# Second cross-attention of a fused transformer kernel: one preparation block instead of two, queries in quarters

## What was changed

The two preparation blocks become one, written out without loops. Wk is centred in the FFN's loop, one of its two row chunks per turn, by DVE. The queries are computed in four quarters of two row tiles; quarters 0 and 2 use banks 4 to 7, quarters 1 and 3 banks 0 to 3, and products of the keys' side stand between them. Row statistics and norms are done for three sets of four tiles (before, the loop also ran them on turns whose results nobody used). The product with `KB` is made per row tile, into four bands of 32 partitions of one bank. Some memsets move from DVE to GpSimd and that of the spare end of `qT` is gone; `Cx` is made after `Cp`. `Marks`, already in the file, counts an engine's steps by name without turns.

```diff
+        biased, centred = c.sem("l0f_biased", ctx), c.sem("l0f_centred", ctx)
+        Wk, mean = c.w["L1_xattn_Wk"], sb("l0f_mean", [P, 2])
...
+                ve.wait_ge(c.loaded["L1_xattn_Wk"], 16)
...
+                    rows = Wk[:, bass.ds(i, 1), :].rearrange("p o n -> p (o n)")
+                    nc.vector.tensor_reduce(mean[:, 0:1], rows, AX_X, ALU.add).then_inc(centred, 1)
+                    ve.wait_ge(centred, 3 * i + 1)
+                    nc.vector.tensor_scalar(mean[:, 1:2], mean[:, 0:1], 1.0 / INNER, None, ALU.mult).then_inc(centred, 1)
+                    ve.wait_ge(centred, 3 * i + 2)
+                    nc.vector.tensor_scalar(rows, rows, mean[:, 1:2], None, ALU.subtract).then_inc(centred, 1)
                     ve.wait_ge(biased, 2 * (i + 1))
                     ve.wait_ge(pe.sem, pe.after("out", i))
...
+def prepare_l1(c, s):
...
+        xn, xn2 = [c.xn, sb("l1p_xn1", [P, HT, D])], [sb(f"l1p_xn2{h}", [P, HT, D]) for h in range(2)]
+        xnT = [sb(f"l1p_xnT{h}", [P, KC, HN]) for h in range(2)]
+        NQ = NT // 2
...
+        qn = [sb(f"l1p_qn{n}", [P, 2, INNER]) for n in range(2)]
+        qbT = [sb(f"l1p_qbT{h}", [P, P]) for h in range(2)]
...
+        q_bank = lambda n: 0 if n % 2 else 4
+        q_tile = lambda n, j: c.PS[:, q_bank(n) + 2 * j:q_bank(n) + 2 * j + 2, 0:384]
...
+                nc.gpsimd.memset(s.KB[:, :], 0.0).then_inc(pool.sem, 1)
+                nc.gpsimd.memset(xl[:, :], 1.0).then_inc(pool.sem, 1)
+                rows_root("20")
+                nc.gpsimd.memset(s.kvl[:, :, NB:NB + TB], 0.0).then_inc(pool.sem, 1)
+                nc.gpsimd.memset(s.VL[:, :], 0.0).then_inc(pool.sem, 1)
+                root("lmv", lmv[:, 1:2], lrs[:, 0:1], lrs[:, 1:2], "lve")
+                rows_root("11")
+                rows_root("21")
+                queries_root(0)
+                root("lvar", lvar[:, :], rl[:, 0:1], rl[:, 1:2], "rve")
+                for n in range(1, NQ):
+                    queries_root(n)
...
+                def queries_stats(n):
+                    ve.wait_ge(pe.sem, pe.at[f"q{n}"])
+                    for j in range(2):
+                        for a in range(2):
+                            op = nc.vector.bn_stats(qst[n][:, j, a, :], q_tile(n, j)[:, a, :])
+                    done(op)
+                    ve.wait_ge(dve.sem, dve.at[f"st{n}"])
+                    for j in range(2):
+                        op = nc.vector.bn_aggr(qmv[n][:, j, :], qst[n][:, j, :, :].rearrange("p a n -> p (a n)"))
+                    done(op)
+
+                def queries_norm(n):
+                    ve.wait_ge(pool.sem, pool.at[f"qrs{n}"])
+                    done(nc.vector.scalar_tensor_tensor(out=shift[n][:, :], in0=qmv[n][:, 1, 0:1], scalar=-1.0, in1=qrs[n][:, 3:4],
+                                                        op0=ALU.mult, op1=ALU.mult))
+                    if n >= 2:
+                        ve.wait_ge(pe.sem, pe.at[f"T{n - 2}_2"])
+                    done(nc.vector.tensor_scalar(qn[n % 2][:, 0, :].rearrange("p (a n) -> p a n", a=2), q_tile(n, 0),
+                                                 qmv[n][:, 0, 0:1], qrs[n][:, 2:3], ALU.subtract, ALU.mult))
+
+                def turned_out(n):
+                    for p in range(2):
+                        ve.wait_ge(pe.sem, pe.at[f"T{n}_{p // 2}"])
+                        op = nc.vector.tensor_scalar(s.qT[:, p, n * 2 * P:(n + 1) * 2 * P], B[q_bank(n) + p // 2][:, (p % 2) * D:(p % 2 + 1) * D],
+                                                     c.col("L1_xattn_q_g", p), c.col("L1_xattn_q_b", p), ALU.mult, ALU.add)
+                    done(op)
...
+                stats("20", lambda t: xn[0][:, t, :])
+                ve.wait_ge(pool.sem, pool.at["KB"])
...
+                done(nc.vector.bn_stats(lst[:, :], cl[:, :]))
+                ve.wait_ge(dve.sem, dve.at["lst"])
+                done(nc.vector.bn_aggr(lmv[:, :], lst[:, :]))
+                ve.wait_ge(pe.sem, pe.at["WkT"])
+                done(nc.vector.tensor_copy(WkcT[:, :, :].rearrange("p (b a) c -> p b (a c)", a=2), c.PS[:, 0:3, :]))
+                scaled("20", lambda t: xn[0][:, t, :], lambda t: xn2[0][:, t, :])
+                ve.wait_ge(pool.sem, pool.at["lrs"])
+                done(nc.vector.tensor_scalar(half_x(xl[:, :]), cl[:, :].rearrange("p (m e) -> p m e", m=KC), lmv[:, 0:1], lrs[:, 1:2],
+                                             ALU.subtract, ALU.mult))
+                ve.wait_ge(dve.sem, dve.at["WkcT"])
...
+                    op = nc.vector.tensor_scalar(s.Wkg[:, p, :], WkcT[:, p, :], kg8[:, p:p + 1], None, ALU.mult)
+                done(op)
+                stats("11", lambda t: c.X[:, HT + t, :])
+                scaled("11", lambda t: c.X[:, HT + t, :], lambda t: xn[1][:, t, :])
+                ve.wait_ge(act.sem, act.at["Cp"])
...
+                done(nc.vector.scalar_tensor_tensor(out=s.Cx[:, 1, XW:XW + P], in0=B[3][:, D + P:2 * D], scalar=1.0 / INNER, in1=tab_g[:, P:D],
+                                                    op0=ALU.mult, op1=ALU.mult))
+                ve.wait_ge(pe.sem, pe.at["bias"])
+                done(nc.vector.tensor_copy(s.Cx[:, :, P:P + 1], B[7][:, 0:KC].unsqueeze(2)))
+                rows_in(0)
+                for m in range(KC):
+                    nc.vector.tensor_scalar(xlgT[:, m, :], B[6][:, m * NB:(m + 1) * NB], c.col("L1_xattn_tab_g", m), None, ALU.mult)
+                    op = nc.vector.tensor_scalar(xlT[:, m, :], B[6][:, m * NB:(m + 1) * NB], c.col("L1_xattn_tab_g", m),
+                                                 c.col("L1_xattn_tab_b", m), ALU.mult, ALU.add)
+                done(op)
+                ve.wait_ge(dve.sem, dve.at["1norm1"])
+                stats("21", lambda t: xn[1][:, t, :])
+                scaled("21", lambda t: xn[1][:, t, :], lambda t: xn2[1][:, t, :])
+                queries_stats(0)
+                ve.wait_ge(pe.sem, pe.at["lvar"])
+                done(nc.vector.tensor_tensor_reduce(junkl[:, :], B[0][0:NB, 0:D + 1], xl[:, 0:D + 1], 1.0, 0.0, ALU.mult, ALU.add, lvar[:, :]))
+                queries_norm(0)
+                queries_stats(1)
+                turned_out(0)
+                ve.wait_ge(pe.sem, pe.at["rlT"])
+                done(nc.vector.tensor_tensor(s.kvl[:, :, 0:NB], xlT[:, :, :], bc(B[7][:, 0:NB], 1, KC), ALU.mult))
+                queries_norm(1)
+                rows_in(1)
+                turned_out(1)
+                queries_stats(2)
+                bias_out(0)
+                queries_norm(2)
+                bias_turned(0)
+                queries_stats(3)
+                queries_norm(3)
+                turned_out(2)
+                turned_out(3)
+                bias_out(1)
+                bias_turned(1)
...
+                def rows(h):
+                    for t in T:
+                        for k in range(KC):
+                            mm = nc.tensor.transpose(B[4 + k][:, t * P:(t + 1) * P], xn2[h][:, t, k * P:(k + 1) * P], c.ident())
+                    done(mm)
+
+                def queries(n, tiles):
+                    for j in tiles:
+                        t = (2 * n + j) % HT
+                        for a in range(2):
+                            for k in range(KC):
+                                mm = nc.tensor.matmul(q_tile(n, j)[:, a, :], xnT[n // 2][:, k, t * P:(t + 1) * P],
+                                                      c.w["L1_xattn_Wq"][:, k, a * 384:(a + 1) * 384], start=(k == 0), stop=(k == KC - 1))
+                    done(mm)
+
+                def turn(n):
+                    te.wait_ge(dve.sem, dve.at[f"qn{n}"])
+                    te.wait_ge(act.sem, act.at[f"qn{n}"])
+                    for b in range(3):
+                        for p in (2 * b, 2 * b + 1):
+                            for j in range(2):
+                                mm = nc.tensor.transpose(B[q_bank(n) + b][:, (p % 2) * D + j * P:(p % 2) * D + (j + 1) * P],
+                                                         qn[n % 2][:, j, p * P:(p + 1) * P], c.ident())
+                        done(mm)
+
+                def bias(h):
+                    te.wait_ge(dve.sem, dve.at[f"eT{2 * h + 1}"])
+                    te.wait_ge(act.sem, act.at[f"eT{2 * h + 1}"])
+                    for p in range(PAIRS):
+                        for t in T:
+                            mm = nc.tensor.matmul(qb_bank(h)[t * S:(t + 1) * S, 0:P], s.KB[:, p * S:(p + 1) * S],
+                                                  s.qT[:, p, h * HN + t * P:h * HN + (t + 1) * P], start=(p == 0), stop=(p == PAIRS - 1))
+                    done(mm)
+
+                def bias_T(h):
+                    te.wait_ge(dve.sem, dve.at[f"qb{h}"])
+                    done(nc.tensor.transpose(qb_bank(h)[:, P:2 * P], qbT[h][:, :], c.ident()))
+
                 for p in range(PAIRS):
                     for k in range(KC):
...
+                done(mm)
+                te.wait_ge(dve.sem, dve.at["xln"])
```

(200 more changed lines are left out.)

137 lines of the change are left out of this document (removed).

## What the kernel has to compute

```python
def _L1_xattn_ref(x, tab_x, tab_g, tab_b, vid_g, vid_b, Wq, Wk, Wv, q_g, q_b, k_g, k_b, Wo, bo):
    # HEADS = 12, DHEAD = 64, INNER = 768, DIM = CTX = 256
    kv_in = layernorm(tab_x, tab_g, tab_b)
    q = layernorm(layernorm(x, vid_g, vid_b) @ Wq, q_g, q_b)
    k = layernorm(kv_in @ Wk, k_g, k_b)
    v = kv_in @ Wv
    q, k, v = (split(q) * scale, split(k), split(v))
    attn = softmax(einsum('bhid,bhjd->bhij', q, k))
    out = einsum('bhij,bhjd->bhid', attn, v)
    return out.transpose(0, 2, 1, 3).reshape(x.shape[0], x.shape[1], INNER) @ Wo + bo

x = x + _L0_ffn_ref(_layernorm(x, axis=-1), ...)
x = x + _L1_xattn_ref(_layernorm(x, axis=-1), ctx_1024, ...)
```

## The kernel as it stood

| what | value |
| --- | --- |
| time, median of 3 runs | 1314.71 us (1314.35 to 1315.2) |
| profiled execution, its own time | 1313.5 us |
| its span | 1311.7 us |
| PE busy over the span | 1080.2 us (82%) |
| DVE busy over the span | 602.1 us (46%) |
| the two preparation blocks (first DMA issue at 486.96, last copy of the query bias at 589.01) | about 102 us |

### One profiled run, no edit

One profiled execution on the slowest core, in us unless ns is written; L12 is line 12 of the kernel. 1 busy time (PEld: TensorE's weight loads), 2 busy tenths in 40 slices (PEclk: granted clock), 3 DMA queues, 4 the chain that ended last, 5 costly groups with the idle time before them and its releaser, 6 DMA issues. The chain is left out here.

```text
span 1311.7 us, 21934 instructions
## 1 busy us (share of the span) xinstructions
PE 1080.2 (82%) x7994; PEld 774.9 (59%) x7994; DVE 602.1 (46%) x1562; ACT 395.0 (30%) x1019; POOL 213.2 (16%) x311
## 2 busy tenths in 40 slices
PE   6989999987566975766899999999982957989997
PEld 3557676664444553434677677777762755555664
DVE  3247666663542123452654555555545643232222
ACT  0144444552231210113433433444331323112221
POOL 5992000001212100111311111211101000000000
PEclk9799999997685997886999999999996957998999
DMA  7011111233000000002110110011014000000001
GB/s 210 17 47 50 50 48 41 59 104 97 0 0 0 0 1 3 1 0 80 46 49 1 49 49 23 26 48 37 1 34 137 1 5 1 0 0 0 1 0 32
DMA packets 48292, 44.31 MB, mean 34 GB/s; under 512 B 13713, under 2 KB 41529, under 8 KB 47961
## 3 DMA queue, kind: packets, MB, share of 16 engines
q1 hardware_dynamic: 44010, 43.26, 11.1%
q10 hardware_dynamic: 4208, 0.12, 0.2%
HBM read 35.80 MB, written 2.33 MB: 29 GB/s over the span
## 5 line engine op out<-in xcount | busy, mean ns | idle before, releaser
L1787 PE MATMUL banks<-l_probsT,l_xh 128*128 128x384 f32 x256 | 88.3, 488 | 5.6 <-DVE l_probsT L2080 5.6
L1763 PE MATMUL banks<-l_kvT,l_QT 128*128 128x257 f32 x384 | 92.3, 390 | 0.0
L1763 PEld LDWEIGHTS banks<-l_kvT,l_QT 128*128 128x128 f32 x384 | 70.9, 191 | 12.5 <-issue 0.2
L2012 DVE CUSTOM_DVE_ANT_0 l_sco<-banks,l_rkB 128x257 f32<-128x257 f32 x96 | 35.7, 423 | 83.3 <-PE banks L1763 83.3
L610 PE MATMUL banks<-l_ctxT,L_xattn_Wk_sb 128*128 128x256 f32 x256 | 65.2, 398 | 7.4 <-DVE l_v L856 5.4
L1787 PEld LDWEIGHTS banks<-l_probsT,l_xh 128*128 128x128 f32 x256 | 46.2, 190 | 32.1 <-issue 3.7
L618 PE MATMUL banks<-L_xattn_Wv_sb,l_ctxT 128*128 128x256 f32 x256 | 61.9, 385 | 1.9 <-ACTq L47 1.9
L2701 PE MATMUL banks<-mo_xnT,moe_W_sb 128*128 128x512 f32 x128 | 59.7, 613 | 2.3 <-DVE mo_xnT L2771 2.3
L762 ACT ACTIVATE l_probs<-banks,l_nmax 128x257 f32<-128x257 f32 x128 | 59.2, 482 | 2.7 <-DVE l_nmax L852 2.7
L2783 DVE SCALAR_TENSOR_TENSOR cross_space<-banks,mo_G,cross_space 128x512 f32 x32 | 22.6, 747 | 80.9 <-PE banks L2723 80.9
L610 PEld LDWEIGHTS banks<-l_ctxT,L_xattn_Wk_sb 128*128 128x128 f32 x256 | 47.0, 193 | 18.9 <-DVE l_v L856 7.6
(11 more groups left out here) (445 smaller groups left out, 2172.2 us busy)
## 6 DMA issues: line engine op xcount, KB each, us to landing
l_ctxT<-in_ctxT SPq DMA_DIRECT2D x32, 257.0 KB, 2.7
l_ck<-in_ctx SPq DMA_DIRECT2D x32, 256.0 KB, 3.4
moe_W_sb<-in_moe_W SPq DMA_DIRECT2D x2, 2048.0 KB, 12.2
l_qTt<-l_qT SPq DMA_DIRECT2D x8, 384.0 KB, 3.6
L_attn_w_sb<-in_L_attn_w SPq DMA_DIRECT2D x3, 768.0 KB, 7.0
l_qt<-l_space SPq DMA_DIRECT2D x8, 256.0 KB, 2.4
x_sb<-in_x SPq DMA_DIRECT2D x1, 1024.0 KB, 6.4
W<-in_cols SPq DMA_DIRECT2D x1, 1024.0 KB, 11.4
```

Source lines behind the costliest of these rows:

```text
L1763: mm = nc.tensor.matmul(B[3 + g][:, 0:KEYS], QT[u % 2][:, k, j, 4 * g:4 * g + 4, :].rearrange("p h q -> p (h q)"), kvT[:, j, k, :], start= ...
L1787: mm = nc.tensor.matmul(B[6 + m][:, 0:384], xh[:, n % TB, h, m * XW:m * XW + P], probsT[:, h, :], start=(h == 0), stop=(h == 1))
L2012: op = nc.vector.tensor_tensor_reduce(sco[:, g, :], B[3 + g][:, 0:KEYS], rkB[:, :], 1.0, -3.0e38, ALU.mult, ALU.max, mx[:, g:g + 1])
```

## Measured

The kernel now needs 2.8% less time.

The changed kernel takes 1281.72 us, median of 4 runs (1271.78 to 1287.83), against 1314.95 us for the kernel before, run beside it. The ratio is 0.9715 (95% interval 0.968 to 0.9749): 33 us faster, where 22 us were forecast and the forecast range, 1285 to 1303, did not reach so low. The profiled execution took 1282.22 us, its span is 1280.4 us.

What follows compares the result with a forecast made beforehand. Neither PE nor DVE bounds the 102.5 us preparation; some 39 us are PE idle in hand-offs. 7.6 + 8.2 + 7 + 3 - 4 = 22 us saved, leaving about 80 us; predicted 1293 us, range 1285 to 1303.

Steps and rivals of the forecast that it cites:

- the three waits that go: Preparation blocks: Wk centring wait 7.6 us, second block's start 8.2 us, and 7 of 13.2 us of query norm wait vanish.
- PE's busy time stays: Merged preparation block: about 80 us would remain for 64 us of PE work, 63.8 us before.
- the bias product, 10.6 us, becomes four times as many of a quarter of the columns, about equal: Query-key-bias product in the preparation: four times as many matmuls of a quarter of the columns, so its 10.6 us stay.
- The centring of Wk: Ahead of the first transposes: moving it into the FFN, where DVE idles 51.0 us, saves PE 7.6 us, free there.
- The query norm: PE's wait before turning queries, 13.2 us: 7 us saved, the chain after quarter 3 staying exposed at half its length.
- The smaller hand-offs: Between turns in the preparation (bias copy, row turning), with norms no longer run twice: perhaps 3 us saved.
- the new waits: Merged preparation block: some 4 us lost, C waiting for the rows' norm on DVE, quarter 1 for the last values' copy.
- The rival, a lower clock through the merged block: PE at 0.60 instead of 0.80: 63.8 us become 85, eating 21 of 22 us saved; chance of slower 0.03.
- the narrow bias products: Rival's second part, preparation block: they cost twice their 10.6 us, giving 1324 us with the lower clock.

## Afterwards

### Why the prediction was wrong

The direction and the three waits that go were right; that PE's busy time stays was not, and the size missed by it: 22 us were forecast and 33 came.

**Main cause of the measured outcome.** The preparation of the second cross-attention shrank from 102.1 to 66.5 us, and three parts of the change made 28.7 of these 35.6 us, as the kernel with all three undone showed (95.2 us). They are, each undone alone: the product of the queries with the key bias (`KB`) in four bands of 32 output partitions (10.0 us), each quarter of the queries multiplied while another quarter is normalised (8.9 us), and query work put into the waits of the keys' work (6.9 us). The prediction had counted the second and third as waits that go, and the first at nothing.

**The step that failed: "the bias product, 10.6 us, becomes four times as many of a quarter of the columns, about equal", and with it "64 us of PE work" that stay.** I counted columns. The product took 3.0 us, as matmuls into different bands of 32 output partitions ran at the same time: the same 48 matmuls took 1.52 us with the bands taken in turns and 4.21 us with six in a row in each band. With the old product put back the preparation was 10.0 us longer, all of it PE busy time; some 2.5 us of that came from its second half running partly at the lower clock, the rest is the product. The diff showed that neighbouring matmuls write different bands (the output's first partition is `t * S`, and `t` is the inner loop); the prediction gave this no price.

**PE's busy time fell by 12.4 us, none was forecast.** 7.6 of it is the bias product. The rest is the net of smaller groups at a higher granted clock (0.87 instead of 0.80 in the stretch): the value products of the last keys went from 4.8 to 2.7 us and the turning of Wk from 2.8 to 1.5, while the product of Wk with itself went the other way, from 5.4 to 8.1. Why the clock rose is open. With the quarters one after another, and PE idle 5.3 us longer, it was 0.80 again; but with the old bias product put back it was 0.82, though PE idled no longer than in the changed kernel (14.8 against 15.7 us).

**Idle time: 22 us forecast, 23.0 measured, by terms that missed in both directions, so the agreement is partly luck.** The centring of Wk was counted with the whole wait ahead of it, 7.6 us, of which 1.9 us stayed. Moved alone into the FFN of the kernel before, the centring took 5.8 us off that wait, but the preparation became only 3.7 us shorter: DVE's other first steps then held the next step of the same chain (1.7 us), and the product of Wk with itself ran at a lower clock (8.4 instead of 5.4 us). Read what the releasing engine has left to do, not the wait alone. That the centring is free in the FFN was right: DVE idled 51.0 us there before and 46.4 after, and from the update of x before the FFN to its own last one it took 67.1 us in both (418.30 to 485.40, 423.69 to 490.80). The query norm was sized at 7 of 13.2 us; the wait fell to 3.8 us, so 9.4 went. The smaller hand-offs (3 us forecast) fell from 10.8 to 3.8 us, and the new waits (4 us forecast) came to 7.2: 4.5 for the normalised last keys, 1.7 ahead of turning the second half's rows, 1.0 ahead of quarter 1. That the wait for the query norm stays only after the last quarter was right (3.4 of the 3.8 us).

**The rival, a lower clock through the merged block (0.60, 1324 us), did not happen**: it was 0.87. Nor did the narrow bias products cost twice their 10.6 us; they cost 3.0.

**What stays open.** Of the 6.8 us that remain with the three parts undone, the centring accounts for about 3.7; the other 3.1 us (block boundary with its wait for the stored values, statistics and norms that nobody used, memsets) were not taken apart.

### What to carry to other kernels

Price small matmuls by where their outputs lie, not by their columns: outputs in different bands of 32 partitions, issued in turns, ran 2.8 times as fast here, and the same matmuls in the wrong loop order did not. To size a change that fills waits, keep two sums, PE idle and PE busy at the granted clock: here the second moved by 12.4 us, 7.6 of it in a product that had been taken as unchanged. And when a wait is taken away, look at what else the engine that ended it must still do before the next step, since that becomes the new wait.

### What the runs showed that was not expected

The stages ahead of the preparation are the same code in the kernels compared here but for the centring, yet the preparation began between 480.9 and 492.4 us in the eight profiles. Part of that is the granted clock of the first 70 us. Two windows, of the kernel before and then of the changed one:

```profile
core 0: us, PE busy (x) PEld busy (x) DVE busy (x) ACT busy (x) POOL busy (x), PEclk, DMA share, GB/s
50.00:60.00 10.00, 10.00 (x18) 4.90 (x17) 3.22 (x7) 0.00 (x0) 9.76 (x6) 0.57 0.00 0
60.00:70.00 10.00, 8.94 (x40) 6.39 (x38) 2.86 (x4) 1.16 (x4) 9.74 (x5) 0.83 0.05 16
```

```profile
core 0: us, PE busy (x) PEld busy (x) DVE busy (x) ACT busy (x) POOL busy (x), PEclk, DMA share, GB/s
50.00:60.00 10.00, 10.00 (x14) 4.04 (x13) 1.63 (x6) 0.00 (x0) 9.77 (x6) 0.50 0.05 19
60.00:70.00 10.00, 10.00 (x39) 7.59 (x38) 4.02 (x5) 0.47 (x2) 7.53 (x4) 0.67 0.00 1
```

PE was busy for 18.9 of the 20 us in the first and throughout in the second, and the granted clock was lower in the second. The first stage's last residual came at 305.80 us in the one and at 311.03 us in the other. Single times of the changed kernel spread over 16 us (1271.78 to 1287.83), those of the kernel before over 15 us in its 19 runs (1310.33 to 1325.04). Effects of 4 to 10 us had therefore to be read from the stretch that the change touches; the times alone resolve only the larger of them.
